# Cross-attention and expert kernel on eight cores: another order and other sources for the work of its first ten microseconds

### What is the reference?

```python
def xattn0(target, source, target_mask, source_mask, Wq, bq, Wk, bk, Wv, bv):
    HEADS, HEAD_DIM, NEG = 16, 8, 1e6
    q = einsum('oc,bct->bot', Wq, target) + bq[None, :, None]
    k = einsum('oc,bcs->bos', Wk, source) + bk[None, :, None]
    v = einsum('oc,bcs->bos', Wv, source) + bv[None, :, None]
    # split in 16 heads of 8 channels
    dot = einsum('bhdt,bhds->bhts', q, k) / sqrt(HEAD_DIM)
    mask = target_mask[:, :, :, None] * source_mask[:, :, None, :]
    dot = mask * dot - (1.0 - mask) * NEG
    amap = softmax(dot, axis=-1) * mask
    return einsum('bhts,bhds->bhdt', amap, v)

x = x + xattn0(layernorm(x), ctx, mask, mask, ...)
x = x + experts0(layernorm(x), ...)      # 16 experts of width 176, top 4, and a shared one of 704
x = x + attend_tokens(layernorm(x), ctx, mask_k, ...)
x = x + experts1(layernorm(x), ...)      # 32 experts of width 96, top 8
```

### What was edited?

- The warming products read a constant 1.0 (one bf16 column, read over and over) instead of a tile of zeros that VectorE clears, and no longer wait for that clear. There are 8 instead of 6 at the start.
- Between the two projections none is left; three come right behind the query projection, one between the first and the second `fill`, and two stay behind the third.
- The selectors are the last 128 columns of `proj`, and their own transfer is gone.
- ScalarE casts its selectors ahead of the high part of the queries. VectorE makes the low part of the keys between the casts of selectors 0 and 2, then the low part of the queries, the first blocks, and the cast of selectors 3.
- `neg_max` and `ident_pad` are cleared on VectorE before `x` arrives, and no longer on GpSimd.

```diff
--- before.py
+++ after.py
@@ -50,7 +50,7 @@
 PIECES = SPLIT_BLOCKS * HALVES
 RING, DOWN_RING = 6, 6
 PROBS = 8
-WARM_START, WARM_PROJ, WARM_EARLY = 6, (1, 1, 1, 2), {2: 1}
+WARM_START, WARM_PROJ, WARM_EARLY = 8, (3, 1, 2), {2: 1}
 WARM_NORM, WARM_COPY, WARM_EXP = (2, 1), 1, 2
 VALUES_LAG = 2
 GATHERED = HEADS // 2 + P // 2
@@ -58,7 +58,8 @@
 
 AT_WK, AT_WQ = 0, P
 AT_BK, AT_BQ, AT_CK, AT_CQ, AT_MASK = range(2 * P, 2 * P + 5)
-N_PROJ = AT_MASK + KT
+AT_SEL = AT_MASK + KT
+N_PROJ = AT_SEL + 4 * P // 4
 AT_IDENT, AT_WV, AT_BV, AT_R0 = 0, P, 2 * P, 3 * P
 R0_COLS = E0 + 2
 N_LATE = AT_R0 + KT * E1
@@ -166,7 +167,6 @@
         memT = sb("memT", [P, KT, P])
         h = sb("h", [P, D])
         proj = sb("proj", [P, N_PROJ])
-        sel_in = sb("sel_in", [P, len(SELECTORS), P], U8)
         sel = sb("sel", [P, QUADS, len(SELECTORS), P], F32R)
         late = sb("late", [P, N_LATE])
         mask_in = sb("mask_in", [P, D])
@@ -233,14 +233,14 @@
         ps_turn, ps_logits = (ps[2][:, 0:P], ps[6][:, 0:P]), (ps[0][:, SHORT:SHORT + R0_COLS], ps[2][:, D:D + E1])
         ps_acc = ps[3][:, 0:D]
 
-        LD = {n: sem("ld_" + n) for n in ("x", "mem", "proj", "sel", "late", "mask_row", "mask_u8", "gather")}
+        LD = {n: sem("ld_" + n) for n in ("x", "mem", "proj", "late", "mask_row", "mask_u8", "gather")}
         ld_w = [[sem(f"ld_w{r}_{b}") for b in range(SPLIT_BLOCKS)] for r in range(RING)]
         ld_down = [sem(f"ld_down{r}") for r in range(DOWN_RING)]
         st_out = sem("st_out")
         pool_chain, dve_chain = sem("pool_chain"), sem("dve_chain")
         mask_cleared = sem("mask_cleared")
-        zeroed, consts, ident_cleared, ident_ready, mask_ready, sel_cleared_V, sel_cleared_A, sel_by_A, sel_by_V, routers_split = (
-            sem(n) for n in ("zeroed", "consts", "ident_cleared", "ident_ready", "mask_ready", "sel_cleared_V", "sel_cleared_A", "sel_by_A", "sel_by_V", "routers_split"))
+        zeroed, consts, max_cleared, ident_cleared, ident_ready, mask_ready, sel_cleared_V, sel_cleared_A, sel_by_A, sel_by_V, routers_split = (
+            sem(n) for n in ("zeroed", "consts", "max_cleared", "ident_cleared", "ident_ready", "mask_ready", "sel_cleared_V", "sel_cleared_A", "sel_by_A", "sel_by_V", "routers_split"))
         names = ("proj", "high", "low", "mask_lhs", "ones", "filled", "stacked", "v_done", "v_ready", "cleared", "blocks_A", "blocks_V", "blocks_P", "s1", "max", "q2_built", "q2_ready", "s2", "exp", "pv", "half_copied", "centre", "deviation", "gathered", "read", "read_turned")
         A = {n: sem("a_" + n) for n in names}
         names = ("stat", "log", "root", "normed", "turned")
@@ -253,7 +253,7 @@
         names = ("g", "silu", "u", "gated", "turned", "copied", "down", "down_hi", "down_lo", "unit_lo")
         F = {n: sem("f_" + n) for n in names}
 
-        N_CONST = 4 + QUADS + 1
+        N_CONST = 3 + QUADS + 1
 
         block = ctx.enter_context(nc.Block())
 
@@ -299,7 +299,7 @@
         def rows_of_selector(c):
 
             r = slice(c * SLOT, (c + 1) * SLOT)
-            return sel[r, c, :, :], sel_in[r, :, :]
+            return sel[r, c, :, :], proj[r, AT_SEL:N_PROJ].bitcast(U8).rearrange("p (s n) -> p s n", s=len(SELECTORS))
 
         def part_of(kind, low):
             return split_qk[:, SELECTORS.index((kind, low)), :]
@@ -370,7 +370,6 @@
         def _(sp):
             sp.dma_start(x[:, :], a["x"]).then_inc(LD["x"], 16)
             sp.dma_start(mem[:, :], a["mem"]).then_inc(LD["mem"], 16)
-            sp.dma_start(sel_in[:, :, :], a["sel"]).then_inc(LD["sel"], 16)
             sp.wait_ge(mask_cleared, 1)
             sp.dma_start(mask_in[0:1, :], a["mask_row"]).then_inc(LD["mask_row"], 16)
             sp.dma_start(late[:, :], a["late"]).then_inc(LD["late"], 16)
@@ -404,8 +403,7 @@
             pool.wait_ge(N[0]["normed"], 1)
             pool.wait_ge(LD["mask_row"], 16)
             pool.tensor_scalar(mask_row[:, :], mask_in[:, :], NEG_K, -NEG_K, ALU.mult, ALU.add).then_inc(mask_ready, 1)
-            link(pool.memset(neg_max[:, :, :, :].bitcast(F32), 0.0))
-            pool.memset(ident_pad[:, :].bitcast(F32), 0.0).then_inc(ident_cleared, 1)
+            pool.wait_ge(max_cleared, 1)
             pool.wait_ge(LD["proj"], 16)
             for t in range(KT):
                 for parity in range(2):
@@ -488,11 +486,10 @@
 
             act.wait_ge(LD["proj"], 16)
             high_part(0, "k", AT_BK)
-            high_part(1, "q", AT_BQ)
-            act.wait_ge(LD["sel"], 16)
             act.wait_ge(sel_cleared_V, SEL_BY_A + 1)
             to, of = rows_of_selector(SEL_BY_A)
             act.activation(to, of, ACT.Copy).then_inc(sel_by_A, 1)
+            high_part(1, "q", AT_BQ)
             for c in range(DIRECT_BLOCKS):
                 act.wait_ge(A["cleared"], c + 1)
                 act.wait_ge(A["filled"], 2 * c + 1)
@@ -650,17 +647,20 @@
             dve.memset(zeros[:, :], 0.0).then_inc(zeroed, 1)
             for c in (0, 1):
                 dve.memset(sel[:, c, :, :].bitcast(F32), 0.0).then_inc(sel_cleared_V, 1)
+            dve.memset(neg_max[:, :, :, :].bitcast(F32), 0.0).then_inc(max_cleared, 1)
+            dve.memset(ident_pad[:, :].bitcast(F32), 0.0).then_inc(ident_cleared, 1)
             dve.wait_ge(LD["x"], 16)
             moments(0, x)
             by_deviation(0)
             dve.tensor_scalar(h[:, :], x[:, :], mv[:, 0:1], rstd[:, 0:1], ALU.subtract, ALU.mult).then_inc(N[0]["normed"], 1)
-            dve.wait_ge(LD["mem"], 16)
-            dve.wait_ge(LD["sel"], 16)
+            dve.wait_ge(LD["proj"], 16)
             dve.wait_ge(sel_cleared_V, 1)
             to, of = rows_of_selector(0)
             dve.tensor_copy(to, of).then_inc(sel_by_V, 1)
-            dve.wait_ge(LD["proj"], 16)
             low_part(0, "k", AT_BK)
+            dve.wait_ge(sel_cleared_A, 1)
+            to, of = rows_of_selector(2)
+            dve.tensor_copy(to, of).then_inc(sel_by_V, 1)
             low_part(1, "q", AT_BQ)
             def blocks(c):
 
@@ -671,10 +671,9 @@
                     dve.tensor_scalar(dst, src, const, None, ALU.add).then_inc(A["blocks_V"], 1)
 
             blocks(0)
-            for c in (2, 3):
-                dve.wait_ge(sel_cleared_A, c - 1)
-                to, of = rows_of_selector(c)
-                dve.tensor_copy(to, of).then_inc(sel_by_V, 1)
+            dve.wait_ge(sel_cleared_A, 2)
+            to, of = rows_of_selector(3)
+            dve.tensor_copy(to, of).then_inc(sel_by_V, 1)
             dve.wait_ge(consts, 2 * KT)
             for i in range(HEADS):
                 if i == DEVIATION_AFTER:
@@ -831,10 +830,12 @@
 
         @block.tensor
         def _(pe):
+            ones = nc.const_aps.tensor(1.0, [P, UNITS], BF16)
+
             def stay_warm(n, bank=7):
 
                 for _ in range(n):
-                    pe.matmul(ps[bank][:, :], zeros[:, 0:P], zeros[:, :], start=True, stop=True)
+                    pe.matmul(ps[bank][:, :], ones[:, 0:P], ones[:, :], start=True, stop=True)
 
             def fill(n):
 
@@ -937,22 +938,20 @@
                                   start=(t == 0), stop=(t == KT - 1), skip_group_check=True)
                 m.then_inc(A["gathered"], 1)
 
-            pe.wait_ge(zeroed, 1)
             stay_warm(WARM_START)
             pe.wait_ge(LD["mem"], 16)
             pe.wait_ge(LD["proj"], 16)
             pe.matmul(ps_proj("k"), proj[:, AT_WK:AT_WK + P], mem[:, :], start=True, stop=True).then_inc(A["proj"], 1)
-            stay_warm(WARM_PROJ[0])
             pe.wait_ge(N[0]["normed"], 1)
             pe.matmul(ps_proj("q"), proj[:, AT_WQ:AT_WQ + P], h[:, :], start=True, stop=True).then_inc(A["proj"], 1)
+            stay_warm(WARM_PROJ[0], 3)
             pe.wait_ge(A["mask_lhs"], 1)
             pe.wait_ge(mask_ready, 1)
+            fill(0)
             stay_warm(WARM_PROJ[1], 3)
-            fill(0)
-            stay_warm(WARM_PROJ[2], 3)
             fill(1)
             fill(2)
-            stay_warm(WARM_PROJ[3], 3)
+            stay_warm(WARM_PROJ[2], 3)
             for i in range(HEADS):
                 m = i - LAG
                 if m >= 0 and m % PER == 0:
@@ -1152,7 +1151,6 @@
     shapes = {"x": [P, D], "mem": [P, D], "proj": [P, N_PROJ], "gather": [P, 2, GATHERED],
               "late": [P, N_LATE], "mask_row": [1, D], "weights": [GROUPS, P, BLOCKS, BLOCK]}
     args = {n: nc.dram_tensor("in_" + n, s, F32, kind="ExternalInput").ap() for n, s in shapes.items()}
-    args["sel"] = nc.dram_tensor("in_sel", [P, len(SELECTORS), P], U8, kind="ExternalInput").ap()
     args["mask_u8"] = nc.dram_tensor("in_mask_u8", [P], mybir.dt.from_np(np.dtype(bool)), kind="ExternalInput").ap()
     out = nc.dram_tensor("out_x", [P, D], F32, kind="ExternalOutput").ap()
     program(nc, args, out)
@@ -1246,8 +1244,9 @@
         mem, mask = a["ctx_2048"][b], a["mask_Bx1x2048_fk1"][b, 0]
         maps.append({
             "in_x": np.ascontiguousarray(by_quad(a["x"][b])), "in_mem": np.ascontiguousarray(mem),
```

(5 more changed lines are left out.)

### Where does the old version spend its time?

One profiled execution on the slowest core, in us unless ns is written; L12 is line 12 of the kernel. 1 busy time (PEld: TensorE's weight loads), 2 busy tenths in 40 slices (PEclk: granted clock), 3 DMA queues, 4 the chain that ended last, 5 costly groups with the idle time before them and its releaser, 6 DMA issues.

```text
span 105.8 us, 1802 instructions; the slowest of 8 cores (104.4 to 105.8 us)
## 1 busy us (share of the span) xinstructions
PE 99.3 (94%) x548; PEld 76.3 (72%) x548; DVE 80.6 (76%) x210; ACT 71.4 (68%) x143; POOL 47.6 (45%) x61
## 2 busy tenths in 40 slices
PE   5799999999989999999999999979999999999990
PEld 2257676665748868688888888637888888897980
DVE  4348999777984689999494949854679999894951
ACT  5548697879851499987667484962199999655400
POOL 7681889999329103974041322310000999600000
PEclk9999999999999999999999999999999999999999
DMA  2999999999999991079999999999990000000001
GB/s 63 150 280 291 328 292 319 336 352 330 291 291 322 259 321 53 6 197 240 237 287 285 313 293 319 335 301 327 313 318 14 6 0 0 0 0 0 0 0 50
DMA packets 6778, 21.46 MB, mean 203 GB/s; under 512 B 881, under 2 KB 1778, under 8 KB 6770
## 3 DMA queue, kind: packets, MB, share of 16 engines
q1 hardware_dynamic: 6626, 21.23, 66.2%
q10 hardware_dynamic: 144, 0.13, 0.5%
HBM read 21.23 MB, written 0.13 MB: 202 GB/s over the span
## 4 chain that ended last, share of the span: by engine, by line
PE 88%; DMA 3%; ACT 2%; POOL 1%; DVE 1%; issue 1%; SPq 0%; POOLq 0%
PE ps L1042 35%; PE ps L1065 15%; PE ps L1082 5%; PE ps L1054 5%; PE ps L892 5%; PE ps L924 4%; PE ps L879 4%; DMA mem<-in_mem 3%; PE ps L837 2%; POOL k_bd L422 1%; PE ps L860 1%; PE ps L944 1%; PE ps L936 1%; PE ps L906 1%; PE ps L1107 1%
## 5 line engine op out<-in xcount | busy, mean ns | idle before, releaser
L349 POOL TENSOR_TENSOR w_lo<-raw,w_hi 128x512 fp32r<-128x512 f32 x19 | 33.2, 1770 | 38.6 <-ACT w_hi L446 38.6
L446 ACT ACTIVATE w_hi<-raw 128x512 fp32r<-128x512 f32 x48 | 27.4, 625 | 0.0
L349 DVE TENSOR_TENSOR w_lo<-raw,w_hi 128x512 fp32r<-128x512 f32 x33 | 25.4, 815 | 0.1
L1042 PE MATMUL ps<-w_hi,hT_hi 128*128 128x512 f32 (+2 forms) x52 | 22.2, 428 | 0.0
L1042 PE MATMUL ps<-w_lo,hT_hi 128*128 128x512 f32 (+2 forms) x52 | 20.4, 393 | 0.0
L749 DVE SCALAR_TENSOR_TENSOR arena<-arena,rout,ps 128x96 f32<-128x96 f32 (+10 forms) x59 | 15.2, 325 | 6.1 <-ACT arena L543 6.0
L1065 PE MATMUL ps<-w_down,unitT 128*128 128x256 f32 (+1 forms) x72 | 17.1, 381 | 0.0
L1042 PE MATMUL ps<-w_hi,hT_lo 128*128 128x512 f32 (+2 forms) x52 | 16.2, 392 | 0.0
L1065 PEld LDWEIGHTS ps<-w_down,unitT 128*128 128x128 f32 (+1 forms) x72 | 13.0, 190 | 1.7 <-issue 0.3
L543 ACT ACTIVATE arena<-ps,rstd 128x512 f32<-128x512 f32 (+1 forms) x13 | 8.7, 681 | 7.9 <-PE ps L1042 7.9
L625 DVE TENSOR_REDUCE neg_max<-ps 128x2 fp32r<-128x512 f32 x16 | 10.6, 689 | 2.4 <-PE ps L879 2.3
(11 more groups left out here) (164 smaller groups left out, 140.5 us busy)
## 6 DMA issues: line engine op xcount, KB each, us to landing
raw<-in_weights SPq DMA_DIRECT2D x26, 512.0 KB, 8.9
w_down<-in_weights SPq DMA_DIRECT2D x13, 512.0 KB, 9.8
late<-in_late SPq DMA_DIRECT2D x1, 224.0 KB, 5.6
proj<-in_proj ACTq DMA_DIRECT2D x1, 131.0 KB, 3.1
x<-in_x SPq DMA_DIRECT2D x1, 128.0 KB, 3.0
mem<-in_mem SPq DMA_DIRECT2D x1, 128.0 KB, 3.4
out_x<-x SPq DMA_DIRECT2D x1, 128.0 KB, 1.9
gather<-in_gather SPq DMA_DIRECT2D x1, 72.0 KB, 12.3
```

Of the source, the lines that this page charges most:

```text
L349: eng.tensor_tensor(piece("lo", j, p), piece("raw", j, p), piece("hi", j, p).bitcast(F32), ALU.subtract).then_inc(lo_done[who], 1)
L446: high = Splitter(act, "A", lambda o, i: act.activation(o, i, ACT.Copy))
L1042: m = pe.matmul(o, rows_part[:, k, :], weights_part[:, slot, b, k * UNITS:k * UNITS + n], start=(i == 0), stop=(i == len(steps) - 1))
```

### How long did it take before?

| what | value |
|---|---|
| time, median of 3 runs | 107.45 us (106.54 to 107.8) |
| profiled execution: its own time | 107.54 us |
| profiled execution: span of the slowest core (core 6) | 105.8 us |
| spans of cores 0 to 7 | 104.9, 104.4, 105.2, 105.6, 105.7, 105.0, 105.8, 105.5 us |
| TensorE busy | 99.3 us (94%) |
| VectorE, ScalarE, GpSimd busy | 80.6, 71.4, 47.6 us |
| chain that ended last, by engine | TensorE 88%, transfers 3%, ScalarE 2%, GpSimd 1%, VectorE 1% |
| chain between 0 and 24 us, by share | transfer of `mem` 14.3%, GpSimd `k_bd` 6.6%, warming products 5.4% |
| transfer of `proj` | 131.0 KB, 3.1 us from issue to landing |
| transfers of `x`, `mem`, selectors | 128, 128, 64 KB; 3.0, 3.4, 4.0 us |

### What happened to the run time?

Change in run time: +0.74%.

The kernel after took 108.24 us (median of 22 runs, 107.26 us at least) against 107.44 us before (22 runs): ratio 1.0074, 95% interval 1.0049 to 1.0100. It became slower, by 0.74%. The profiled execution took 107.64 us, with a slowest span of 105.4 us (core 7); the one of before took 107.54 us with a slowest span of 105.8 us. So the profile of after looks better than that of before, while the kernel is slower. Two things that no single profile of it shows are in the records of all executions, core by core.

The account below looks back on a forecast made before the run. TensorE works almost without a gap behind about 12 us, so the first stage only shifts the end; overlapping gains of at most 1.0 us, less the added costs, net 0.7 us: 106.7 us, 8 in 10 for 106.0 to 107.6.

Parts of the forecast that it names:

- a shift of the first stage by 0.7 us: Up to about 12 us: what the first stage gains arrives at the end one for one, net 0.7 us less.
- the larger transfer: Load of proj, grown from 131 to 195 KB: estimated to hold the first projection back by 0.2 us.
- the step that failed: Three warming products behind the second projection: 1.3 us slow, 0.65 us fast, where the keys' low part would be awaited anyway.
- the way to the slow side: Before the first fill: TensorE stays slow, three products delay it 0.6 us, late proj adds 0.4; 108.3 us, no own chance.
- a second step that missed: Ahead of the first projection: eight warming products of 0.46 us end near 4.4 us, all but closing the gap on every core.
- my sum: First stage: three overlapping savings of at most 1.0 us, against the proj transfer and three warming products; net 0.7 us less.
- a saving by moving ScalarE's 0.63 us: Selector cast, ending at 8.31 us just ahead of the first blocks: moves to where ScalarE would wait for the query projection.
- an earlier rise of the rate: TensorE around the projections: it speeds up earlier; the mask product took 0.42 us on core 6, 0.27 us on core 0.
- The clears on VectorE: Clears moved to VectorE at the start: they fall into its wait for x and cost nothing.

### Why was the prediction wrong?

I had forecast 106.7 us, as a shift of the first stage by 0.7 us; the kernel took 108.24 us instead of 107.44. The main cause is the larger transfer of `proj`: with the selectors taken out of it again and all else kept, the span of the slowest core fell from 106.04 to 105.11 us, below the 105.57 us of the kernel before. Of the mean difference in time of 0.79 us, 0.47 us lies in the span of the slowest core and 0.32 us outside every span, where about half of it goes with three warming products. Against both stands a gain in the span that was real.

**Inside the span: the selectors in the transfer of `proj`.** With that alone added to the kernel before, the slowest span was 106.01 us against 105.70 us beside it. In the kernel after it is worth 0.93 us (0.66 to 1.20), as there the three warming products meet the late cores; the kernel after without both was not run. Over the profiled executions of all kernels, `x` was first used at 3.55 us on average with the selectors apart (56 cores, none at 4.2 us or later) and at 3.87 us with them in `proj` (32 cores, 7 of them at 4.2 us or later). I had priced the larger transfer at 0.2 us for the first projection, and so for the time. The mean of the arrivals is not far off (0.3 us for `x`, 0.26 us for the first projection), but the metric is the slowest of eight cores, and what grew most was the tail: the deviation of the arrival of `x` went from 0.19 to 0.34 us. The transfer of `proj` is issued from another queue than `x` and `mem` and at the same moment as `x`. On the slowest core of each profile `x` took 3.5 us to land beside 195 KB and 3.0 us beside 131 KB. The Trainium skill, "DMA: Bandwidth & Descriptors", section "Queues, rings and completion order", says that each DMA engine takes turns between its queues packet by packet; the landings fit that.

**The three warming products behind the query projection.** Beside the price of the transfer, this is the step that failed: I had put these products at nothing, because the first fill (the product that spreads the keys over the four groups of rows) would wait for the low part of the keys anyway, at the slow rate as well as at the fast one. I kept the case in which they delay the fill as the way to the slow side. That case is what happens, though not on every core: 25 of 200 cores needed 106.2 us or more after the change, and an execution has eight chances to draw one, so 16 of 25 had one (6 of 73 before). On the one that was recorded, TensorE was idle for 0.32 us ahead of the first projection, ran at 1.2 GHz until after 9 us, and began the first fill's mask product at 8.21 us, 1.2 us after the low part of the keys was ready. Without the three products no core of 80 reached 106.2 us, and the slowest span was 105.74 us, 0.30 us less (-0.01 to 0.61). They do most harm with the late arrivals: with the selectors in their own transfer and the three products kept, no core of 80 needed 105.6 us in the kernel after, and two of 80 (106.1 and 106.5 us) when only the warming was changed in the kernel before. Behind this stands a second step that missed, that the eight products at the start all but close the gap ahead of the first projection on every core: they end at 4.35 us, and in the two profiles of the kernel after the first projection began at 4.21 to 4.82 us, by the arrival of `mem`.

At nearly the same gap (0.32 and 0.40 us) one core took 1.22 us for its second projection, the slow rate, and another 0.70 us, the fast one. The Trainium skill, "TensorE: Matmul & The Clock Gate", Part 1, says that the moment at which the clock is released varies from run to run, because it isn't tied to the start of the kernel; the traces agree.

**Outside the span.** I had taken the time outside the spans as a constant, and no term of my sum stood for it. It is one before the change: 1.80 us with a deviation of 0.05 over 73 executions, and 2.12 us after it. Without the three products it was 1.95 us, so that 0.17 us of the 0.32 (0.05 to 0.28) goes with them and 0.15 us stays, whose cause is open. With 548 TensorE products, whatever else was changed, it was never over 2.2 us (0 of 102 executions); with 551 it was in 18 of 62. The new warming with an early begin and a constant, but without its three products, had 1.78 us in the kernel before, and with them 2.21 us, so the begin and the constant are free and the three products cost 0.4 us there. In the three profiled executions where the time less the slowest span was 2.21 us or more, one to three cores began to fetch another 16 KB of instructions 1.2 to 1.8 us behind their last one; in the other eight no core did. That the end waits for this fetch is not shown: on the slowest core of 106.5 us the fetch began 1.81 us behind the last instruction and ended after 2.80 us, but the whole execution ended after 2.53. Why the jump occurs in 16 of 44 executions with the new warming and in 2 of 18 where the three products stand elsewhere is open too. The Trainium skill, "Runtime: NRT & Kernel Launch", section "Instruction fetch mechanics", says that an engine fetches its instructions in blocks of 16 KiB by itself, and that the cost of crossing into another block is mostly hidden. The size agrees with the records; whether this fetch costs the time, or only comes with it, no run here shows.

**The cast of the selectors.** I had booked a saving by moving ScalarE's 0.63 us into a wait for the query projection. Two readings speak against it. On core 6 before the change the cast was not on the chain: it and the first blocks were done by 8.81 us, and the next copy waited for TensorE (ScalarE's timeline).

```profile
8.34 0.47 ACT L501 ACTIVATE k_bd<-ps,proj 32x256 fp32r<-32x256 f32 x1
9.03 0.47 ACT L464 ACTIVATE q_st<-ps,proj 128x256 fp32r<-128x256 f32 x1 [0.23 <-PE ps L860]
```

And after the change, at the fast rate, there is no wait to hide it in: on core 6 the query projection began at 5.10 us and took 0.70 us, while the high part of the queries began at 6.52 us, right behind the cast. The chain of waits went over the cast on 1 and 4 of 8 cores in the two profiles of the kernel before, and on 6 and 7 of 8 in the two of the kernel after. This is read from the traces; the new order of casts was not tried by itself.

**What was right, and what was luck.** There is a gain in the span: with the new warming alone the slowest span was 105.11 us against 105.70 beside it, and in the kernel after with the selectors apart 105.11 us against 105.44. It goes with an earlier rise of the rate: the first fill's mask product was a slow one (0.40 us or more) on 10 of 40 profiled cores with the old warming and on 1 of 48 with the new. In the time it isn't clear of the noise: with the new warming and without the three products, in the kernel before, the median was 106.79 us against 107.55 us, and the interval of the ratio still touches 1 (0.9918 to 1.0001). The clears on VectorE cost nothing that could be seen, and what the first 10 us win or lose does reach the end one for one: in the profiles the span was the start of `k_st`'s copy plus 95.6 to 95.8 us, as a mean over the cores. The bad case that I had reckoned at 108.3 us names the mechanism that was found, but that it lies so near to 108.24 us is luck: 0.32 us of the loss is outside the spans, where it had nothing, and its delay strikes one core in eight.

### What carries over to other kernels?

On several cores the price of a change at the start is set by the tail of the arrivals and not by their mean, so compare the spans of all cores over many executions; one profile showed this change from its better side. A product that only keeps TensorE warm belongs where it can't stand ahead of work that is ready, should the rate be still low. And compare the time less the slowest span as well: it stood at 1.80 us over 73 executions of one kernel, and was up to 0.6 us longer, as a mean, in the kernels with changes to their first 10 us.

### What did the runs show of the hardware?

- A larger transfer on ScalarE's queue (195 instead of 131 KB), with 64 KB less behind `x` and `mem` on SyncE's queue, made these land later: both by 0.3 us on average, and the spread of `x` over cores went from 0.19 to 0.34 us.
- The recorded granted clock was 1.000 on a core whose TensorE worked at 1.2 GHz until after 9 us; only the durations of its products tell.
- With three more products of TensorE the time behind the last instruction was 0.4 to 1.1 us longer than 1.80 us in 18 of 62 executions; it was never that long in 102 executions without them.
- A bf16 product that reads one column of a constant over and over took 3.57/8 = 0.45 us, like one that reads a tile of zeros (2.74/6 = 0.46 us).
